# Two triangular inverses turned on chip, the first scan's sums in another bank, and six extra matmul instructions after each of three scan steps

## The chip, the cores and the metric

The kernel runs on the 8 cores of one Trainium2 chip, each core on four of the 32 images. The metric is the device time in microseconds (us) of the slowest core, as a median of several runs. Beside it stands one profiled execution, whose trace all rows below come from.

## The reference

An edge filter is followed by two transformer layers. The change sits in the attention of the second one, which is a gated delta rule over 256 tokens and 16 heads of 16 columns:

```python
q, k, v = (silu(short_conv(x @ W.T, conv)) for W, conv in ((Wq, conv_q), (Wk, conv_k), (Wv, conv_v)))
beta = sigmoid(x @ Wb.T)
q, k = l2norm(q), l2norm(k)
q = q * dk ** (-0.5)
def step(S, inp):                                   # one token
    q_t, k_t, v_t, b_t = inp
    v_new = (v_t - einsum('bhd,bhdm->bhm', k_t, S)) * b_t[..., None]
    S = S + einsum('bhd,bhm->bhdm', k_t, v_new)
    return S, einsum('bhd,bhdm->bhm', q_t, S)
o = o * rsqrt(mean(o * o) + EPS) * o_norm_w         # then @ Wo.T
```

It is followed by a mixture of 8 experts (top 2 of a softmax), computed for all tokens.

## The kernel before

All arithmetic of this stage is in fp32; TensorE runs a matmul of it as two instructions. The recurrence is done in chunks: 8 chunks of CH = 32 tokens for each of NB = 4 images. Within a chunk a unit triangular matrix of 32x32 for each head (128 such matrices an image, the "lanes") is inverted by substitution, elementwise, with one matrix to a partition: 31 steps, each a `multiply` (line 1516) and a `subtract` (line 1521). Image 0 is done on VectorE in the PSUM banks "pair"; image 1 on GpSimd in SBUF; images 2 and 3 together on VectorE in the four banks "ab" (`TOGETHER`). VectorE's 62 steps are called slots, and `FIRST_DVE` names the slots behind which it does something else.

The inverse is needed in another layout: `inv[n % 2]`, 128 rows by 32 matrices by 128 columns, zero but for four blocks of 32x32 on the diagonal of each. `store` on SyncE's queue writes the lanes to DRAM (line 1538), for the images in PSUM behind a copy by ScalarE (`y_out`, line 1746), and `place` reads them back, with row and matrix exchanged, in four DMAs an image (line 1550). `inv[1]` is the space of `k_head`, and is cleared by a memset on GpSimd in the middle of its substitution (line 1611). Images 2 and 3 use the tiles of images 0 and 1 again.

Then TensorE applies the inverse to the weighted keys and values (`apply`, line 1866, four parts an image, W0 to W3 and V0 to V3 in the plan), ScalarE and VectorE put even and odd heads together ("w" and "v", lines 1749 and 1630), and V is turned to tokens (`turn_v`, T, line 1880; copy "t", `v_tokens`, line 1642). Meanwhile TensorE computes the scores q k' in 32 matmuls (line 1841), into the banks "c" and "d" in turn, and ScalarE evicts each (line 1736) and builds the one-head copies of q between them (line 1729, eight copies twice an image). GpSimd masks them (line 1593). `FIRST_PE` and `FIRST_ACT` name the score behind which W, V, T of images 0 and 1, and their evictions, are done.

The scan goes over the images in two pairs, p = 0 and 1, in 14 steps each: `update` c (line 1911; the first one of a pair zeroes the bank with one matmul, line 1907), `new_state` on VectorE (line 1658, reading `p_S`), `predict` c + 1 (line 1893), `new_u` on VectorE (line 1653). `BESIDE` lists, step by step between commas, what each engine does behind that step: W, V, T, w, v, t of images 2 and 3 in the first scan; in the second O, K, e, n, q, R, r (output, its normalization and turning). Each engine walks that list in order and takes the entries that it knows. So no engine reorders: what waits, holds up what is behind it.

`p_S` is the bank "a0", part of "ab", for both scans, so the first `update` waits for `y_out(2)`:

```python
p_v, p_S, p_u = path.p_v, path.p_k, path.p_n          # banks a1, a0, c
...
    if p == 0:
        pe.wait_ge(s_y, Y_OUT[2])
```

Behind the scans come the projection, the normalization and the experts, on TensorE almost alone (lines 2255 and 2264).

## Time and profile before

| | us |
|---|---|
| median of 3 runs | 609.15 (608.66 to 638.3) |
| profiled execution | 606.38 |
| its span on the slowest core | 604.5 |
| spans of the eight cores | 600.7 to 604.5 |
| TensorE busy | 521.7 (86%) |
| VectorE busy | 347.9 (58%) |
| ScalarE busy | 204.2 (34%) |
| GpSimd busy | 170.6 (28%) |
| mean granted clock of TensorE, by core | 0.914 to 0.921 |

Busy times are sums over the span, for the slowest core. The granted clock is a share of 2.4 GHz; in this stage it is 1.00 or 0.50 (1.2 GHz). The 1.9 us between the span and the time of the profiled execution lie around the span.

### The profile page before, as it was taken

How to read it: one execution, taken by the hardware profiler on the slowest of the kernel's cores; microseconds unless marked ns; L12 is line 12 of the kernel's file. 1: busy time of each engine (PE TensorE's matmuls, PEld its weight loads, DVE VectorE, ACT ScalarE, POOL GpSimd, SP SyncE). 2: the span in 40 equal slices, each digit the busy share in tenths (PEclk: the TensorE clock that was granted, in tenths of full speed). 3: DMA queues.
4: the chain of work that ended last, by engine and by line, in shares of the span. 5: the costliest groups of instructions: out<-in, count | busy, mean ns of one | idle time of the engine just before them, and what ended most of it. 6: DMA issues, size and time to landing. Idle time of an engine off the chain costs nothing. (4 is left out here: it accounts for less than half of the span.)

```text
span 604.5 us, 9071 instructions; the slowest of 8 cores (600.7 to 604.5 us)
## 1 busy us (share of the span) xinstructions
PE 521.7 (86%) x3640; PEld 388.8 (64%) x3640; DVE 347.9 (58%) x774; ACT 204.2 (34%) x350; POOL 170.6 (28%) x196
## 2 busy tenths in 40 slices
PE   9999978898987977878868498788976999999997
PEld 7776645656655655656644154476855788888885
DVE  6153576854897377648799997335365233343422
ACT  0025324422613241243486768400013222222221
POOL 0200100308033601505277989930000220201100
PEclk9998899989999967977958779879799799999999
DMA  6602001000000000000054522242700000000000
GB/s 156 166 1 54 1 1 54 1 1 18 2 1 18 1 1 1 18 1 17 36 104 106 93 54 33 87 88 62 219 0 2 18 18 18 17 18 1 7 12 18
DMA packets 52443, 23.10 MB, mean 38 GB/s; under 512 B 38943, under 2 KB 50737, under 8 KB 52401
## 3 DMA queue, kind: packets, MB, share of 16 engines
q1 hardware_dynamic: 52180, 22.46, 14.9%
q8 instruction: 29, 0.48, 0.3%
q10 hardware_dynamic: 221, 0.06, 0.1%
q14 instruction: 13, 0.11, 0.1%
HBM read 16.22 MB, written 6.29 MB: 37 GB/s over the span
## 5 line engine op out<-in xcount | busy, mean ns | idle before, releaser
L2255 PE MATMUL m_pH<-lanes_then_lead_in,head_then_expert_weights 128*128 128x256 f32 x256 | 62.9, 390 | 0.0
L54 POOL TENSOR_TENSOR idle_pool<-idle_pool 1x1 f32<-1x1 f32 x14 | 4.8, 343 | 203.9 <-DVE ln_mv L784 202.3
L2264 PE MATMUL m_pY<-head_then_expert_weights,m_hid 128*128 128x256 f32 x256 | 60.3, 379 | 0.0
L2159 DVE SCALAR_TENSOR_TENSOR m_acc<-m_pY,m_gate,m_acc 128x256 f32<-128x256 f32 x56 | 24.5, 480 | 59.7 <-PE m_pY L2264 59.7
L2200 ACT ACTIVATE m_hid<-m_pH,m_bi 128x256 f32<-128x256 f32 x64 | 26.8, 469 | 82.4 <-PE m_pH L2255 82.4
L2255 PEld LDWEIGHTS m_pH<-lanes_then_lead_in,head_then_expert_weights 128*128 128x128 f32 x256 | 48.9, 195 | 7.7 <-issue 1.3
L2264 PEld LDWEIGHTS m_pY<-head_then_expert_weights,m_hid 128*128 128x128 f32 x256 | 48.5, 190 | 6.5
L818 DVE TENSOR_TENSOR att<-p_ab,causal 128x768 f32<-128x768 f32 x32 | 30.5, 952 | 29.5 <-PE p_ab L1200 29.5
L1593 POOL TENSOR_TENSOR d_qk_causal<-d_qk_causal,causal 128x512 f32<-128x512 f32 x32 | 39.3, 1304 | 0.0
L1200 PE MATMUL p_ab<-feats 64*128 64x256 f32 (+1 forms) x256 | 31.8, 370 | 6.7 <-DVE att L818 6.7
L1200 PEld LDWEIGHTS p_ab<-feats 64*128 64x128 f32 x256 | 23.6, 199 | 18.6 <-DVE att L818 9.0
L54 POOL TENSOR_TENSOR m_idle_pool<-m_idle_pool 1x1 f32<-1x1 f32 x4 | 0.7, 183 | 110.8 <-DVE m_mv L382 110.8
L1135 PE MATMUL p_c<-idle_pe 128*128 128x256 f32 x120 | 31.0, 401 | 0.0
L1040 ACT ACTIVATE fsq<-p_ab,sqscale 128x1024 f32<-128x1024 f32 x16 | 17.8, 1113 | 33.7 <-PE p_ab L1181 33.7
L1841 PE MATMUL p_d<-head_then_expert_weights,qkv_of_images 128*128 128x512 f32 x32 | 20.5, 727 | 6.9 <-ACT d_qk_causal L1736 6.6
L1729 ACT ACTIVATE head_then_expert_weights<-qkv_of_images,head_sum 128x256 f32<-128x256 f32 x64 | 26.3, 496 | 0.0
L1135 PE MATMUL p_ab<-idle_pe 128*128 128x256 f32 x96 | 26.0, 434 | 0.0
L1135 PEld LDWEIGHTS p_c<-idle_pe 128*128 128x128 f32 x120 | 22.1, 195 | 4.5 <-issue 0.2
L1135 PEld LDWEIGHTS p_ab<-idle_pe 128*128 128x128 f32 x96 | 20.6, 219 | 5.7 <-issue 2.4
L902 DVE SCALAR_TENSOR_TENSOR yc<-raw,cwh,yc 128x256 f32<-128x256 f32 x54 | 24.1, 516 | 0.0
L1334 PE MATMUL p_pair<-xT,w 128*128 128x256 f32 x96 | 22.9, 388 | 0.9 <-ACT xT L1101 0.7
L1841 PE MATMUL p_c<-head_then_expert_weights,qkv_of_images 128*128 128x512 f32 x32 | 18.7, 668 | 5.4 <-ACT d_qk_causal L1736 5.4
(280 smaller groups left out, 1062.6 us busy)
## 6 DMA issues: line engine op xcount, KB each, us to landing
head_then_expert_weights<-in_w_in SPq DMA_DIRECT2D x1, 2048.0 KB, 11.4
head_then_expert_weights<-in_w_dn SPq DMA_DIRECT2D x1, 2048.0 KB, 18.1
xin<-in_x SPq DMA_DIRECT2D x12, 132.0 KB
xin<-in_x SPq DMA_DIRECT2D x24, 65.0 KB
scr_lanes_k<-d_kk_of_chunks SPq DMA_DIRECT2D x3, 512.0 KB, 2.7
scr_h<-h SPq DMA_DIRECT2D x4, 256.0 KB, 2.2
lanes_then_lead_in<-scr_lanes_k SPq DMA_DIRECT2D x8, 128.0 KB, 3.6
d_squares<-scr_lanes_k SPq DMA_DIRECT2D x8, 128.0 KB, 3.7
```

Source lines behind the costliest of these rows:

```text
L818: nc.vector.tensor_tensor(att[:, w % 2, :, :], psc[:, :, 0:T + P], causal[:, :].unsqueeze(1).to_broadcast([P, 2, T + P]), ALU.mult).then_i ...
L902: last = nc.vector.scalar_tensor_tensor(yc[:, o, :], raw[:, o, k:k + T], cwh[:, o, k:k + 1], yc[:, o, :], ALU.mult, ALU.add)
L1135: mm(dst, idle_pe[:, T:T + P], idle_pe[:, 0:T], start=True, stop=True)
L1200: last = mm(psc[:, i, cols], feats[rows, 1, PAIR_OF[w], keys], feats[rows, 0, PAIR_OF[w], queries], start=True, stop=True)
L1334: last = mm(pf[:, r % 2, o * T:(o + 1) * T], w1[:, k, (2 * r + o) * P:(2 * r + o + 1) * P], xT3[:, k, :], start=(k == 0), stop=(k == CT - 1))
L1593: TT(heads, heads, causal[:, 0:P].unsqueeze(1).to_broadcast([P, GH, P]), ALU.mult).then_inc(s_mq, 1)
L1729: last = A(q_head[:, c, h, :], q[n][:, c, :], ACT.Copy, scale=head_sum[:, h:h + 1])
L1841: mm(bank_of(m)[:, :], k[n][:, c, half], q_head[:, c, h:h + GH, half], start=True, stop=True).then_inc(s_g, 1)
L2159: last = nc.vector.scalar_tensor_tensor(acc[:, t, :], pY[e % 2][:, t, :], gate[parity][:, t, e:e + 1], (acc if e else h3[parity])[:, t, :] ...
L2200: last = A(hid[:, e % 2, c, :], pH[e % 2][:, c, :], ACT.Gelu_apprx_tanh, bias=bi[:, e, c:c + 1])
L2255: last = mm(pH[e % 2][:, f, :], wi[:, e, c, f * P:(f + 1) * P], xT[parity][:, c, :], start=(c == 0), stop=(c == CT - 1))
L2264: last = mm(pY[e % 2][:, t, :], hid[:, e % 2, c, t * P:(t + 1) * P], wd[:, e, c, :], start=(c == 0), stop=(c == CT - 1))
```

## The change

1. The first scan's sums go to bank "d" (`p_S` becomes a list); the second scan's stay in "a0". The first `update` waits for the last score's eviction instead of `y_out(2)`.
2. `y_out(2)`, `y_out(3)`, their two stores and the eight placing DMAs are gone. Instead VectorE turns the blocks of 32x32 straight from PSUM (`turn_lanes`, "L2", "L3", 128x1024 each), and ScalarE copies the four blocks of an image to their places (`blocks`, "b2", "b3", four copies each of 32 partitions by 1024).
3. `inv[1]` is cleared by ScalarE (`clear_second`, 128x4096, behind score 9's eviction) instead of GpSimd.
4. The copies t0 and t1 go from VectorE to ScalarE (`tokens_out`); t2 and t3 stay.
5. W1, V1, T1 come behind scores 19, 21 and 25 instead of 21, 23 and 27, with VectorE's part two slots earlier.
6. In the first scan W, V, T of images 2 and 3 come one step earlier, and T3 ahead of the last `predict`.
7. `awake` ("y3" in the plan, behind steps 0, 1 and 2): three 128x256 matmuls of constants into a free bank, six instructions.

```diff
@@ -1369,7 +1369,8 @@
     TOGETHER = 2
-    Y_IN, Y_OUT = {2: 1, 3: 2}, {0: 3, 2: 4, 3: 5}
+    Y_IN, Y_OUT = {2: 1, 3: 2}, {0: 3}
+    CLEARED = 4
     assert QUADS * MB == P and CT * HB == H and GROUPS % CT == 0
@@ -1400,7 +1401,8 @@
         in_psum = {0: flat(banks["pair"][:, :, :]), 2: flat(banks["a"]), 3: flat(banks["b"])}
-        stored_from = [lane_k[0], lane_y[1], last_two[:, 0, :, :], last_two[:, 1, :, :]]
+        stored_from = [lane_k[0], lane_y[1]]
+        lanes_turned = {n: last_two[:, n - 2, :, :] for n in (2, 3)}
         lane_p = [sb("d_lane_products0", [P, 2 * (CH * CH // 4 + CH)]), sb("d_lane_products1", [P, CH * CH // 4 + CH])]
@@ -1414,12 +1416,13 @@
-        p_v, p_S, p_u = path.p_v, path.p_k, path.p_n
+        p_v, p_u = path.p_v, path.p_n
+        p_S = [banks["d"], path.p_k]
         both = [banks["pair"][:, 0, :], banks["pair"][:, 1, :]]
...
         p_o = [both, path.p_gram]
-        p_t = [p_S if n == NB - 1 else banks["d"] for n in range(NB)]
+        p_t = [path.p_k if n == NB - 1 else banks["d"] for n in range(NB)]
@@ -1429,10 +1432,12 @@
         s_one = sem("d_lane_y0_is_one")
-        s_y = sem("d_lane_y_moved")
+        s_y = sem("d_lane_y_moved_then_second_inverse_wide_cleared")
         s_inv = [sem(f"d_substitution_step{i}") for i in range(TOGETHER + 1)]
         s_yst = sem("d_lane_y_stored")
-        s_iw = [sem(f"d_inverse_wide{i}_loaded") for i in range(2)]
+        s_iw = sem("d_inverse_wide_loaded")
+        s_yT = sem("d_lane_y_turned")
+        s_block = sem("d_blocks_of_inverse_wide")
         s_wvp = sem("d_w_then_v_in_psum")
@@ -1462,16 +1467,16 @@
-        FIRST_PE = {11: ("W", 0), 13: ("V", 0), 16: ("T", 0), 21: ("W", 1), 23: ("V", 1), 27: ("T", 1)}
-        FIRST_ACT = {11: ("w", 0), 13: ("v", 0), 21: ("w", 1), 23: ("v", 1)}
-        FIRST_DVE = {43: ("w", 0), 46: ("v", 0), 48: ("t", 0), 53: ("w", 1), 56: ("v", 1), 58: ("t", 1)}
-        BESIDE = (",,,,W20 W21,W22 W23,V20 V21 w2,V22 V23,W30 v2 W31,T2 W32,t2 W33 V30,w3 V31,V32 V33,v3 T3 t3",
+        FIRST_PE = {11: ("W", 0), 13: ("V", 0), 16: ("T", 0), 19: ("W", 1), 21: ("V", 1), 25: ("T", 1)}
+        FIRST_ACT = {11: ("w", 0), 13: ("v", 0), 16: ("t", 0), 19: ("w", 1), 21: ("v", 1), 25: ("t", 1)}
+        FIRST_DVE = {43: ("w", 0), 46: ("v", 0), 51: ("w", 1), 54: ("v", 1)}
+        BESIDE = ("L2 b2 y3,L3 b3 y3,y3,W20 W21,W22 W23,V20 V21 w2,V22 V23,W30 v2 W31,T2 W32,t2 W33,V30 w3 V31,V32 V33,v3 T3,t3",
                   "O04 O00,O01,O02,O03,O14 O10 e0,O11 K0,O12 n0,O13,q0,e1 R0,K1 r0 n1,,q1,R1 r1")
...
         def works(text):
-            return [(w[0], *(int(i) for i in w[1:])) for w in text.split()]
+            return [("y", int(w[1:])) if w[0] == "y" else (w[0], *(int(i) for i in w[1:])) for w in text.split()]
@@ -1540,15 +1545,15 @@
-                sp.wait_ge(s_yst, 16 * (n + 1) if n < 2 else 16 * NB)
-                if n < 2:
-                    sp.wait_ge(s_eye, 5 + n)
+                sp.wait_ge(s_yst, 16 * (n + 1))
+                if n == 0:
+                    sp.wait_ge(s_eye, 5)
                 else:
-                    sp.wait_ge(s_wvp, 2 * (n - 1))
+                    sp.wait_ge(s_y, CLEARED)
                 for c in range(QUADS):
...
                     sp.dma_start(inv[n % 2][rows, :, rows], lanes_y[n, c].rearrange("m s t -> s m t")
-                                 ).then_inc(s_iw[n % 2], 16)
+                                 ).then_inc(s_iw, 16)
@@ -1568,10 +1573,6 @@
                 place(n)
-            for n in range(2, NB):
-                store(n)
-            for n in range(2, NB):
-                place(n)
@@ -1605,10 +1606,6 @@
                 subtract(pool, nc.gpsimd, ON_POOL, i)
-                if i == STEPS // 2:
-                    pool.wait_ge(path.s_kkp, NB)
-                    nc.gpsimd.memset(inv[1][:, :, :], 0.0).then_inc(s_eye, 1)
             for n in range(NB):
@@ -1625,6 +1622,12 @@
+            def turn_lanes(n):
+                if n == 2:
+                    dve.wait_ge(s_inv[TOGETHER], 2 * STEPS)
+                nc.vector.transpose(lanes_turned[n].rearrange("p m t -> p t m"), lane_y[TOGETHER][:, n - 2, :, :].rearrange(
+                    "p s t -> p t s")).then_inc(s_yT, 1)
             def odd_heads(dst, src):
@@ -1656,7 +1659,7 @@
                 TT(half_state[p] if c == QUADS - 1 else state[:, :, :],
-                   p_S[:, :].rearrange("p (g e) -> p g e", g=2 * CT),
+                   p_S[p][:, :].rearrange("p (g e) -> p g e", g=2 * CT),
                    same_head[:, :].unsqueeze(1).to_broadcast([P, 2 * CT, P]), ALU.mult).then_inc(s_S, 1)
@@ -1694,7 +1697,7 @@
-            DO = {"w": w_ready, "v": v_ready, "t": v_tokens, "s": scan, "e": o_ready, "n": o_var, "q": o_normed,
+            DO = {"w": w_ready, "v": v_ready, "t": v_tokens, "L": turn_lanes, "s": scan, "e": o_ready, "n": o_var, "q": o_normed,
                   "a": residual, "l": normed}
@@ -1741,9 +1744,25 @@
+            def blocks(n):
+                sc.wait_ge(s_yT, n - 1)
+                sc.wait_ge(s_wvp, 2 * (n - 1))
+                for i in range(QUADS):
+                    rows = slice(i * CH, (i + 1) * CH)
+                    A(inv[n % 2][rows, :, rows], lanes_turned[n][rows, :, :], ACT.Copy).then_inc(s_block, 1)
             def y_out(n):
-                sc.wait_ge(s_inv[min(n, TOGETHER)], 2 * STEPS)
+                sc.wait_ge(s_inv[n], 2 * STEPS)
                 A(stored_from[n].rearrange("p s t -> p (s t)"), in_psum[n], ACT.Copy).then_inc(s_y, 1)
+            def clear_second():
+                sc.wait_ge(path.s_kkp, NB)
+                A(inv[1], causal[:, 0:P].unsqueeze(1).to_broadcast([P, MB, P]), ACT.Copy, scale=0.0
+                  ).then_inc(s_y, 1)
+            def tokens_out(n):
+                sc.wait_ge(s_vTp, n + 1)
+                A(u[:, :, n, :], p_vT[n][:, :].rearrange("p (a c) -> p a c", a=NT), ACT.Copy).then_inc(s_v, 1)
@@ -1788,7 +1807,7 @@
-            DO = {"w": applied_w, "v": applied_v, "e": o_even, "n": o_out, "q": o_root, "r": o_turned,
+            DO = {"w": applied_w, "v": applied_v, "t": tokens_out, "b": blocks, "e": o_even, "n": o_out, "q": o_root, "r": o_turned,
                   "m": weigh, "x": turned}
@@ -1807,6 +1826,8 @@
                     y_out(0)
+                if m == GROUPS + 1:
+                    clear_second()
                 if n + 1 < NB:
@@ -1818,10 +1839,8 @@
                     DO[what](of)
-            y_out(2)
-            y_out(3)
             for what, *of in REST:
-                if what in DO:
+                if what in DO and what != "t":
                     DO[what](*of)
@@ -1846,11 +1865,14 @@
                     if i == 0:
-                        pe.wait_ge(s_iw[n % 2], 16 * QUADS * (n // 2 + 1))
+                        if n < 2:
+                            pe.wait_ge(s_iw, 16 * QUADS * (n + 1))
+                        else:
+                            pe.wait_ge(s_block, QUADS * (n - 1))
                         if n == 1:
...
                         elif n == 2:
-                            pe.wait_ge(s_y, Y_OUT[3])
+                            pe.wait_ge(s_yT, 2)
                         elif n == 3:
@@ -1874,7 +1896,7 @@
                 if n == 2:
-                    pe.wait_ge(s_y, Y_OUT[2])
+                    pe.wait_ge(s_yT, 1)
                 for c in range(CT):
@@ -1885,8 +1907,6 @@
                     pe.wait_ge(s_wv, 4 * p + 4)
-                if (p, c) == (0, 1):
-                    pe.wait_ge(s_qk, NB * GROUPS)
                 for j in range(2):
@@ -1901,14 +1921,14 @@
                     if p == 0:
-                        pe.wait_ge(s_y, Y_OUT[2])
+                        pe.wait_ge(s_qk, NB * GROUPS)
                     zeros = inv[0][rows, :, CH:2 * CH].rearrange("p (b m) t -> p b m t", b=2)[:, 0, :, :]
-                    mm(p_S[:, :], k_tok[2 * p][rows, a, 0:P], zeros, start=True, stop=True)
+                    mm(p_S[p][:, :], k_tok[2 * p][rows, a, 0:P], zeros, start=True, stop=True)
                 for j in range(2):
...
                         m = j * CT + g
-                        last = mm(p_S[:, m * P:(m + 1) * P], k_tok[2 * p + j][rows, a, g * P:(g + 1) * P],
+                        last = mm(p_S[p][:, m * P:(m + 1) * P], k_tok[2 * p + j][rows, a, g * P:(g + 1) * P],
                                   u[rows, a, 2 * p + j, g * P:(g + 1) * P], start=False, stop=True,
@@ -1981,11 +2001,16 @@
+            def awake(times):
+                for _ in range(times):
+                    mm(both[1][:, 0:T], ident[:, :], causal[:, 0:T], start=True, stop=True)
             def turn_x(n):
...
             DO = {"P": project, "X": turn_x, "W": apply_w, "V": apply_v, "T": turn_v, "s": scan,
-                  "O": output, "K": o_tokens, "R": turn_o}
+                  "O": output, "K": o_tokens, "R": turn_o, "y": awake}
             path.head_sums(pe, 2, sq)
```

## Rows read from the trace of the kernel before

**Rows 1.** The page, part 4: the chain that ended last, by engine.
```profile
PE 22%; DVE 0%; issue 0%
```

**Rows 2.** Timeline of TensorE, 350 to 406 us: start, duration, what, idle time before.
```profile
350.13 3.67 PE L1866 MATMUL p_pair<-d_inverse_wide,g_ak_and_bv 128*32 128x128 f32 x64 [0.81 <-DMA d_inverse_wide<-scr_lanes_y]
...
368.69 2.02 PE L1866 MATMUL p_pair<-head_then_expert_weights,g_ak_and_bv 128*32 128x128 f32 x64
...
385.95 1.09 PE L1907 MATMUL p_ab<-d_inverse_wide,g_k_tok 32*128 32x512 f32 x2 [1.69 <-ACT d_squares L1746]
...
388.72 1.91 PE L1893 MATMUL p_c<-d_state,qkv_of_images 128*32 128x128 f32 x8 [0.78 <-DVE d_state L1658]
391.40 2.07 PE L1911 MATMUL p_ab<-qkv_of_images,g_k_tok 32*128 32x128 f32 x8 [0.77 <-DVE qkv_of_images L1653]
...
403.18 1.16 PE L1911 MATMUL p_ab<-qkv_of_images,g_k_tok 32*128 32x128 f32 x8
...
405.16 1.04 PE L1893 MATMUL p_c<-lanes_then_lead_in,qkv_of_images 128*32 128x128 f32 x8
```

**Rows 3.** Windows: busy time of PE, PEld, DVE, ACT, POOL; granted clock; DMA.
```profile
362.00:366.00 4.00, 2.06 (x6) 0.76 (x6) 3.86 (x7) 3.33 (x8) 4.00 (x5) 1.00 0.91 133
...
382.00:386.00 4.00, 2.31 (x7) 0.68 (x5) 1.11 (x5) 3.12 (x6) 4.00 (x5) 1.00 0.00 0
...
388.00:390.00 2.00, 1.28 (x7) 1.07 (x8) 0.66 (x1) 0.00 (x0) 2.00 (x3) 0.58 0.62 246
...
402.00:404.00 2.00, 2.00 (x40) 1.80 (x32) 0.69 (x1) 0.69 (x1) 0.00 (x0) 1.00 0.00 0
...
418.00:420.00 2.00, 0.43 (x5) 0.28 (x4) 1.45 (x2) 0.04 (x1) 0.00 (x0) 1.00 0.09 4
...
422.00:424.00 2.00, 2.00 (x10) 1.65 (x9) 0.26 (x1) 0.00 (x0) 0.00 (x0) 0.62 1.04 304
```

**Rows 4.** Timeline of ScalarE, 367 to 387 us.
```profile
367.94 0.60 ACT L1736 ACTIVATE d_qk_causal<-p_d 128x512 f32<-128x512 f32 x1 [0.42 <-PE p_d L1841]
368.43 3.29 ACT L1729 ACTIVATE head_then_expert_weights<-qkv_of_images,head_sum 128x256 f32<-128x256 f32 x8
...
384.30 0.60 ACT L1736 ACTIVATE d_qk_causal<-p_c 128x512 f32<-128x512 f32 x1 [0.26 <-PE p_c L1841]
384.79 1.94 ACT L1746 ACTIVATE d_squares<-p_ab 128x1024 f32<-128x1024 f32 x2
```

**Rows 5.** Timeline of GpSimd, 337 to 341 us.
```profile
337.79 3.51 POOL L1611 MEMSET head_then_expert_weights<- 128x4096 f32 x1
```

**Rows 6.** Timeline of SyncE's DMA queue: the placing DMAs of images 1 and 2.
```profile
361.37 2.23 SPq L1550 DMA_DIRECT2D head_then_expert_weights<-scr_lanes_y  x4
...
389.81 3.03 SPq L1550 DMA_DIRECT2D d_inverse_wide<-scr_lanes_y  x4
```

**Rows 7.** Timeline of VectorE, 363 to 391 us.
```profile
363.41 0.68 DVE L1642 COPY qkv_of_images<-p_pair 128x512 f32<-128x512 f32 x1
...
372.81 0.75 DVE L1630 SCALAR_TENSOR_TENSOR qkv_of_images<-p_pair,parity,qkv_of_images 128x512 f32<-128x512 f32 x1 [2.11 <-ACT qkv_of_images L1749]
...
387.97 0.69 DVE L1658 TENSOR_TENSOR d_state<-p_ab,same_head 128x512 f32<-128x512 f32 x1 [4.73 <-PE p_ab L1911]
390.67 0.68 DVE L1653 TENSOR_TENSOR qkv_of_images<-qkv_of_images,p_c 32x512 f32<-32x512 f32 x1 [2.00 <-PE p_c L1893]
```

**Rows 8.** Groups by line and form: count, busy us, mean ns.
```profile
L1334 PE MATMUL p_pair<-xT,w 128*128 128x256 f32 x96 | 22.9, 388 | 0.9 <-ACT xT L1101 0.7 <-ACT raw L1109 0.2
...
L810 DVE TENSOR_TENSOR feats<-fsq,qk_then_one_head 128x1024 f32<-128x1024 f32 x8 | 10.8, 1346 | 0.3
```

**Rows 9.** Timeline of TensorE, 417 to 427 us, between the scans.
```profile
417.11 1.04 PE L1893 MATMUL p_c<-d_state,qkv_of_images 128*32 128x128 f32 x8
...
421.16 1.12 PE L1907 MATMUL p_ab<-d_inverse_wide,g_k_tok 32*128 32x512 f32 x2 [0.78 <-DVE qkv_of_images L1642]
...
426.50 1.27 PE L1893 MATMUL p_c<-d_state,qkv_of_images 128*32 128x128 f32 x5
```

## Prediction

> **What bounds the kernel now.** I read the page first: the chain that ended last is TensorE alone for 22% of the span, that is its last 133 us [rows 1]. So whatever is saved in the middle reaches the end one to one, provided TensorE's last stage simply starts sooner. Then I read TensorE's timeline where the change sits, from the 32 score matmuls (line 1841) to the end of the first scan. There TensorE isn't full. The scan is a loop through two engines: predict (line 1893), VectorE's subtraction (1653), update (1911), VectorE's masking (1658). Its first rounds are long: the first predict is at 388.72, the first real update at 391.40, and predict 4 comes only at 405.16 [rows 2], that is 5.5 us a round; from there predict 7 at 417.11 [rows 9] takes three rounds, 4.0 each. The windows say why: the granted clock is 1.00 until 386, 0.58 in 388 to 390, and back at 1.00 from 402; those are the 2.4 and 1.2 GHz levels, and the fall comes behind a stretch with TensorE busy 2.31 of 4.00 us [rows 3]. It happens again between the scans: busy 0.43 of 2.00 us, then 0.62 in 422 to 424. But 362 to 366, with 2.06 of 4.00, kept its clock [rows 3], so a gap doesn't always cost it. Ahead of the scan stands ScalarE: its last score eviction ends at 384.90, then it copies both last inverses out of PSUM in 1.94 us, and the first update starts at 385.95, when the first of these copies is done [rows 2, 4].
>
> **The change, part by part, against the profiled execution.**
>
> *W1, V1, T1 earlier on TensorE (behind scores 19, 21, 25 instead of 21, 23, 27).* Score 20 now stands behind W1, 2.02 us of matmuls [rows 2], so its eviction (367.94 now) and the eight copies of 3.29 us behind it [rows 4] come 1.9 us later. Two things are given back: w1's 0.57 of ScalarE time stood between those copies and the rest, and now stands ahead of them; T1's 0.43 no longer stands among the last scores but in a wait for an eviction. Last eviction: 384.90 + 1.9 - 0.57 - 0.43 = 385.8. W1 must be loaded by 366.8. Its DMAs are issued at 361.37 now, behind GpSimd's substitution; without the 3.51 us memset in the middle of that they go out at 357.9 [rows 5, 6], so there is cover even if they take some 5 us to land.
>
> *The clearing of the second inverse on ScalarE.* Nearest price: 1024 columns in 0.97 [rows 4], so 4096 in 3.5 to 3.9 us. It stands behind score 9's eviction. Queued behind it are the evictions of scores 10 and 11, which get 1 to 2 us late, and behind those w0. But TensorE has score 11 in the queue already and then waits for the first inverse until 350.13 and runs W0 for 3.67 us [rows 2]; w0 can't start before 353.8. Cost 0; without that cover up to 2 us.
>
> *t0 and t1 on ScalarE.* VectorE loses two copies of 0.68 [rows 7], ScalarE gains two. t0 falls in a gap of 0.7, t1 ahead of eviction 26, which waits for its matmul anyway. Cost 0 to 0.5. VectorE, which also loses part of its 2.11 us stall on w1 [rows 7], ends its substitution some 2 us sooner; but what comes next on it is new_state 0, for which it already waits 4.73 us [rows 7]. This alone gains nothing.
>
> *Sums in bank d.* The first update no longer waits for ScalarE's copy of the inverses, but for the last eviction: 385.8 instead of 385.95. The moved bank gains 1.0 and the later scores take 0.9 of it. With that, new_state 0 is at 387.87 (now 387.97 [rows 7]).
>
> *The six extra instructions (three 128x256 matmuls) after steps 0, 1 and 2.* Ninety-six such instructions fill 22.9 us [rows 8], 0.24 each, so 1.43 a group; at the low clock they would be up to 2.7. TensorE's free windows are the waits of 0.78 for VectorE [rows 2], so each group delays what follows by some 0.6. In exchange TensorE is busy from 385.8 without a break, where it had 2.0, then 1.9 of work with waits between, and I take the clock to stay up. Predict takes 1.04 instead of 1.91, and update 1.16 instead of 2.07 [rows 2].
>
> *The turning on VectorE and the block copies.* L2 and L3 move 1024 columns each. Bounds, if strides cost nothing: above, 1.35, as two tensors of 1024 columns multiplied; below, the 0.68 of a copy of 512 columns from PSUM [rows 7, 8], which half the columns cost. I take 1.25, near the row of the same length, less its second input. VectorE's wait between new_state 0 and new_u 1 is 2.00 [rows 7] and shrinks to about 1.7: hidden. ScalarE is idle then. Four copies of 32x1024 at 0.97 [rows 4] are 3.9 us: from 389.8 to 393.7, and the second set to 397.6. W20 wants its blocks at 395.05: 1.3 us of cover. W30 wants its own at about 403. What this takes out is the two stores and eight placing DMAs, of which the first set was issued only at 389.81 [rows 6]. On SyncE's queue the last two small loads move up with that; the experts' weights behind them still wait for V3. GpSimd's masks start 3.5 us sooner and wait for the evictions. Both cost nothing.
>
> *The new order, at the high clock* (a following step starts 1.07 after predict, 1.19 after update, 0.75 after VectorE's part began): predict 1 at 389.2 (behind the extra group), new_u 390.3, update 1 at 391.6, predict 2 at 394.05, W20 W21 to 396.1, update 2 at 396.1, W22 W23, predict 3 at 398.2, update 3 at 400.3, predict 4 at 402.4 instead of 405.16: **-2.8**. From predict 4 to predict 7 it is 11.95 now [rows 2, 9]. T3 now stands ahead of predict 7 and waits for new_state 6 and v3: predict 7 comes 3.1 after update 6 instead of 2.0, and two applied halves in the step before add 0.2: 13.25. From predict 7 to the second scan's first update it was 4.05 (417.11 to 421.16, with T3 in between [rows 9]); now only new_u 7 and t3 follow: 2.4. Second scan at 402.4 + 13.25 + 2.4 = 418.05: **-3.1**. Its steps aren't changed, and the chain behind it shifts with it. The profiled execution becomes 606.38 - 3.1 = 603.3. The median is 609.15, 2.8 above the profiled one, so the forecast is 609.15 - 3.1 = **606.0**.
>
> *A rule against the change.* L2 reads PSUM and writes SBUF with 128 bytes from one element to the next. All rows of VectorE above run along neighbouring elements, so no row here prices that. If such a step costs double, L2 takes 2.5: new_u 1 slips by 0.8, new_state 1 by another 1.3, W20 finds its blocks at 395.0, just in time.
>
> The Trainium skill, SBUF — State Buffer (section on the DMA port swizzle), says that consecutive accesses in one 16-byte line run at full bandwidth and each crossing pays a penalty; no run here shows it, and by it the doubled case above is the one to expect. The Trainium skill, VectorE: DVE Perf Modes (The three transpose paths), gives 311 ns for turning 128x128 of bf16; eight times that, an estimate for 1024 columns, is 2.5 us, by which the sum would be about -1.0.
>
> **The rivals.**
>
> *A. The forecast*: clock kept in the first scan, lost again between the scans, 606.0. For: between update 6 and the second scan TensorE still waits about 1.4 and 1.4 us.
>
> *B. The clock is kept there too.* For: TensorE's work there is spread over 4 us, not 0.43 of 2.00. Worth: from the first update (421.16) to predict 1 (426.50) it took 5.34 [rows 9]; at the high clock it is 2.0 of update, 1.1 of O04 and 0.6 of O00, 3.7. Predict 1 then takes 1.04 instead of 1.91. Together 2.5: 606.0 - 2.5 = 603.5.
>
> *C. Turning by strides is slow.* L2 and L3 at 2.5: +2.1, so 608.1. Only from about 3.4 us each would it eat the whole gain.
>
> *D. The other side, slower: the clock falls in spite of the extra groups.* Place: steps 0 to 3. Each extra group is then up to 2.7 against a wait of 0.78, so three of them add 1.9 each, 5.8; the first scan keeps its old half-clock lengths otherwise, and ends 0.3 sooner by the new order at its end: 609.15 + 5.5 = 614.7. It decides if the clock is lost before the first group and doesn't return until W20; below some 3 us at half clock the change still wins. Against: scores run until 385.1, and only 0.7 us is idle before the first update, where it was 1.69 [rows 2].
>
> *E. The change doesn't do what it says:* W20 waits for its blocks (copies of 1.5 us instead of 0.97, +1) or W1's earlier place delays the last scores more than reckoned (+1), so that about 1 is left: 608.
>
> **How the numbers follow.** A 0.40, B 0.20, C 0.14, D 0.06, E 0.20. The likeliest is A, 606.0. The range takes in B, C and E, with 1 to 2 us for the terms sized by nearest rows (the extra group 1.3 to 1.5, the last eviction 385.1 to 386.3): 601.5 to 610. D lies outside, and with it half of what E could hold. Two per cent, about what a measurement of this kernel can tell from no change, is 12 us; no case reaches 597, and 621 would need D twice over: faster 0.03, same 0.94, slower 0.03.
>
> **What the profile of the changed kernel would show.** Clock at 1.00 through 386 to 402; first update at 385.8 (within 0.7); predict 1 right behind the extra group, at 389.2; predict 4 at 402.4; the second scan at 418. L2 near 1.25, or near 2.5 if C. ScalarE's four copies at 0.97 each, W20 without a wait. TensorE's clock at 418 to 424 tells A from B. I'm wrong if the last eviction is later than 386.5, if turning takes over 3 us, or if the clock falls by 390.

## The result and the profile after

The changed kernel takes 607.11 us in the median of 16 runs, against 609.17 for the kernel before. The ratio is 0.9960, with a 95% interval of 0.9943 to 0.9978: 2.4 us less, with 1.3 to 3.5 in the interval. The forecast was 3.1 less, a median of 606.0. Runs in which one die lagged at a lower clock are left out of all ratios here; of the kernel called e9 they left too few for one.

The profiled execution doesn't show this gain at its slowest core. Its slowest core has a span of 606.3 us (604.5 before) and its fastest one 598.0 (600.7 before):

```profile
core 1: 598.0 us, clock 0.927
...
core 3: 606.3 us, clock 0.915
```

The mean of the eight spans fell by 1.3 us, from 603.0 to 601.6. The two profiled executions aren't typical either: 606.38 is near the lowest time of the kernel before (606.26), and 608.07 is one of the five highest of the changed one's 16. The spread between the cores is larger than the change. So I read this stage in all eight cores, not in the slowest one alone, and cut it at marks in TensorE's timeline. The means of eight cores, in us, are:

| | before | predicted | after |
|---|---|---|---|
| start of W0 to end of the last score | 33.20 | +0.9 | 36.67 |
| to the first update | 1.69 | -1.0 | 0.78 |
| to predict 4 | 19.26 | -2.6 | 16.62 |
| to the second scan's first update | 15.99 | -0.35 | 15.51 |
| to its last predict | 30.02 | 0 | 28.90 |
| to the router's first matmul (line 2231, after 2256) | 19.05 | 0 | 20.26 |
| sum | 119.21 | -3.1 | 118.74 |

The first scan and the way to the second gave what was reckoned, and the second scan 1.1 us more. The score stage in front of them took 3.5 us more instead of 0.9, and the end took 1.2 us more. In these two executions the stage is 0.5 us shorter in all; the table shows where single steps changed, and doesn't locate the 2.4 us of the medians.

The first scan on TensorE, the slowest core of the changed kernel (start, duration, what, idle time before):

```profile
390.67 1.09 PE L1927 MATMUL p_d<-d_inverse_wide,g_k_tok 32*128 32x512 f32 x2 [0.78 <-ACT d_qk_causal L1739]
...
392.58 1.56 PE L2007 MATMUL p_pair<-causal,ident 128*128 128x256 f32 x6
394.08 1.06 PE L1913 MATMUL p_c<-d_state,qkv_of_images 128*32 128x128 f32 x8
395.07 1.56 PE L2007 MATMUL p_pair<-causal,ident 128*128 128x256 f32 x6
396.56 1.15 PE L1931 MATMUL p_d<-qkv_of_images,g_k_tok 32*128 32x128 f32 x8
...
406.89 1.04 PE L1913 MATMUL p_c<-lanes_then_lead_in,qkv_of_images 128*32 128x128 f32 x8
```

Against [rows 2]: the wait in front of the first update is 0.78 instead of 1.69, with ScalarE's eviction as its releaser instead of the copy of an inverse. TensorE goes from one thing to the next without a wait, predict takes 1.06 instead of 1.91 and update 1.15 instead of 2.07. Predict 1 comes 3.41 us after the first update (3.4 was reckoned, from 385.8 to 389.2; 2.77 before), and predict 4 after 16.2 instead of 19.3.

VectorE in the same stretch of the same core, with the same columns:

```profile
392.69 0.69 DVE L1661 TENSOR_TENSOR d_state<-p_d,same_head 128x512 f32<-128x512 f32 x1 [8.41 <-PE p_d L1931]
393.30 1.95 DVE L1628 STREAM_TRANSPOSE d_squares<-p_ab 128x1024 f32<-128x1024 f32 x1
395.28 0.68 DVE L1656 TENSOR_TENSOR qkv_of_images<-qkv_of_images,p_c 32x512 f32<-32x512 f32 x1
395.99 1.97 DVE L1628 STREAM_TRANSPOSE d_squares<-p_ab 128x1024 f32<-128x1024 f32 x1
398.00 0.69 DVE L1661 TENSOR_TENSOR d_state<-p_d,same_head 128x512 f32<-128x512 f32 x1
```

ScalarE in the same core, the clearing, the last eviction and then the block copies:

```profile
345.67 3.62 ACT L1760 ACTIVATE head_then_expert_weights<-causal 128x4096 f32<-128x4096 f32 x1
...
389.93 0.60 ACT L1739 ACTIVATE d_qk_causal<-p_c 128x512 f32<-128x512 f32 x1 [0.29 <-PE p_c L1860]
395.29 4.29 ACT L1752 ACTIVATE d_inverse_wide<-d_squares 32x1024 f32<-32x1024 f32 x4 [4.76 <-DVE d_squares L1628]
399.60 4.29 ACT L1752 ACTIVATE head_then_expert_weights<-d_squares 32x1024 f32<-32x1024 f32 x4
```

Where [rows 7] show a wait of 2.00 in front of new_u 1, there is none left: a turning takes 1.95, and new_u starts right behind it. By the distance from predict 1 it is 1.20 against the usual 1.07, so 0.13 late; new_state 1 is 0.25 late, which the extra group behind update 1 covers. The block copies take 1.07 each, and W20 finds its blocks at 399.58, just in time. Clearing costs ScalarE 3.62.

The clock, in windows of the same core (busy PE, PEld, DVE, ACT, POOL; granted clock; DMA):

```profile
350.00:354.00 4.00, 3.30 (x64) 3.10 (x64) 3.79 (x7) 0.26 (x1) 3.37 (x9) 0.50 0.00 0
...
366.00:370.00 4.00, 3.79 (x16) 1.39 (x19) 2.84 (x5) 2.08 (x5) 4.00 (x4) 0.58 0.29 93
...
382.00:386.00 4.00, 3.32 (x5) 1.38 (x6) 2.07 (x7) 2.67 (x6) 4.00 (x4) 0.71 0.00 0
...
392.00:394.00 2.00, 2.00 (x12) 1.52 (x11) 1.31 (x2) 0.00 (x0) 2.00 (x3) 1.00 0.00 0
...
396.00:400.00 4.00, 4.00 (x33) 3.09 (x33) 2.66 (x2) 3.90 (x5) 0.00 (x0) 1.00 0.00 0
...
424.00:426.00 2.00, 2.00 (x12) 1.74 (x10) 0.69 (x1) 0.00 (x0) 0.00 (x0) 0.67 1.07 245
...
452.00:454.00 2.00, 2.00 (x10) 1.40 (x9) 0.95 (x2) 0.27 (x1) 0.00 (x0) 0.50 0.03 8
```

Where [rows 3] have 0.58 at 388 to 390, the first scan now has 1.00. But in this core the clock is still low at W0 (350 to 354), falls twice more in the score stage, again between the scans (at 424, so later in the second scan than before, where 422 to 424 had 0.62), and at 452.

### The profile page after: what moved, and what is told of

It reads as the page before. It is cut to its first block and busy times, and to the rows that moved or that the text cites. A ratio compares the mean times of both kernels' runs of the same rounds, so it can differ in the third digit from the quotient of the medians.

```text
span 606.3 us, 9105 instructions; the slowest of 8 cores (598.0 to 606.3 us)
## 1 busy us (share of the span) xinstructions
PE 526.2 (87%) x3658; PEld 389.3 (64%) x3658; DVE 350.6 (58%) x774; ACT 215.1 (35%) x359; POOL 167.2 (28%) x195
## 5 line engine op out<-in xcount | busy, mean ns | idle before, releaser
L818 DVE TENSOR_TENSOR att<-p_ab,causal 128x768 f32<-128x768 f32 x32 | 30.5, 952 | 31.3 <-PE p_ab L1200 31.1
L1040 ACT ACTIVATE fsq<-p_ab,sqscale 128x1024 f32<-128x1024 f32 x16 | 17.8, 1115 | 35.2 <-PE p_ab L1181 35.2
L1860 PE MATMUL p_d<-head_then_expert_weights,qkv_of_images 128*128 128x512 f32 x32 | 22.2, 783 | 6.3 <-ACT d_qk_causal L1739 6.0
L1860 PE MATMUL p_c<-head_then_expert_weights,qkv_of_images 128*128 128x512 f32 x32 | 22.1, 779 | 5.3 <-ACT d_qk_causal L1739 5.3
L1334 PE MATMUL p_pair<-xT,w 128*128 128x256 f32 x96 | 24.6, 409 | 0.9 <-ACT xT L1101 0.7
```

Of the source, the lines that this page charges most:

```text
L818: nc.vector.tensor_tensor(att[:, w % 2, :, :], psc[:, :, 0:T + P], causal[:, :].unsqueeze(1).to_broadcast([P, 2, T + P]), ALU.mult).then_i ...
L1334: last = mm(pf[:, r % 2, o * T:(o + 1) * T], w1[:, k, (2 * r + o) * P:(2 * r + o + 1) * P], xT3[:, k, :], start=(k == 0), stop=(k == CT - 1))
L1860: mm(bank_of(m)[:, :], k[n][:, c, half], q_head[:, c, h:h + GH, half], start=True, stop=True).then_inc(s_g, 1)
```

## The experiments

Every kernel changes one thing in the changed kernel, if nothing else is said. Ratios are to the kernel before, with 95% intervals; the changed kernel has 0.9960 (0.9943 to 0.9978). The stretches are those of the table above, in means of eight cores.

| | ratio | score | gap | to predict 4 | to 2nd scan | 2nd scan | end |
|---|---|---|---|---|---|---|---|
| e1 old points | 0.9966 (0.9936-0.9997) | 34.77 | 0.78 | 17.62 | 16.17 | 29.26 | 20.31 |
| e2 no extra matmuls | 1.0055 (1.0032-1.0078) | 35.20 | 0.78 | 19.37 | 15.51 | 28.92 | 19.84 |
| e3 before, with extra | 0.9992 (0.9965-1.0019) | 34.34 | 1.70 | 17.78 | 16.00 | 29.74 | 20.35 |
| e4 clearing on GpSimd | 0.9996 (0.9973-1.0018) | 37.91 | 0.78 | 16.81 | 15.84 | 29.07 | 20.26 |
| e5 a group between the scans | 0.9959 (0.9929-0.9989) | 35.96 | 0.78 | 16.82 | 15.51 | 29.00 | 20.99 |
| e6 score gaps filled | 0.9952 (0.9923-0.9982) | 34.67 | 0.78 | 16.62 | 16.13 | 29.34 | 20.34 |
| e7 all gaps filled | 0.9965 (0.9930-1.0000) | 33.62 | 0.78 | 17.82 | 15.87 | 28.89 | 18.77 |
| e8 turning with other strides | one run | 36.53 | 0.78 | 16.83 | 15.51 | 28.95 | 20.23 |
| e12 gaps filled, t on VectorE | one run | 33.59 | 0.78 | 17.84 | 15.84 | 28.95 | 19.68 |

**e1: W1, V1, T1 where they were.**

```diff
-FIRST_PE = {..., 19: ("W", 1), 21: ("V", 1), 25: ("T", 1)}
+FIRST_PE = {..., 21: ("W", 1), 23: ("V", 1), 27: ("T", 1)}
```

> The changed kernel with W1, V1, T1 and their evictions back behind scores 21, 23 and 27 (VectorE's part behind slots 53 and 56); all else as changed. From the start of W0 to the end of the last score, the mean of the eight cores was 33.2 us before and 36.7 after. Theory 1 (the earlier place holds up score 20's eviction and the copies behind it, and the longer gap in front of score 26 lets the clock fall): the stretch goes back to 33 to 34.5, and the time falls by 1.5 to 3 us against the changed kernel. Rival (the 3.6 us clearing and the two copies added to ScalarE cost it): the stretch stays at 36 to 37, the time within 0.7 us of the changed kernel.

The score stage went from 36.67 to 34.77, a little above the 33 to 34.5 of theory 1; the time didn't fall (0.9966 beside 0.9960). The stage is noisy, as other kernels that share it word for word show: 36.67, 35.20 (e2), 35.96 (e5) and 36.53 (e8), in the mean 36.1. By that mean the earlier place costs 1.3 us. Where the clock is at 1.00 from W0 to the last score it costs as much: 34.04 in core 1 of the changed kernel against 32.75 and 32.86 in cores 0 and 2 of e1.

The gain went elsewhere: seven of e1's eight cores needed 17.8 us from the first update to predict 4, where six of eight needed 16.2 in the changed kernel, although the program of that stretch is the same. Core by core it looks like one fall that comes in either of two places. In the changed kernel cores 0, 2, 3, 4, 6 and 7 have a low clock right behind score 26, and these six keep it in the first scan; cores 1 and 5 keep it behind score 26 and lose it at the scan's first group. e5 and e8 have the same program on TensorE up to predict 4. Of the 24 cores of the three kernels, 17 fall behind score 26, and 16 of these keep the clock in the first scan; the other seven all lose it there. Core 1 of the changed kernel, in two windows behind its score 26 and at its first group (columns as above):

```profile
376.00:380.00 4.00, 4.00 (x9) 1.53 (x10) 1.35 (x5) 2.81 (x6) 4.00 (x4) 1.00 0.00 0
...
384.00:386.00 2.00, 2.00 (x7) 1.61 (x7) 1.63 (x2) 0.00 (x0) 2.00 (x3) 0.55 0.00 0
```

Moving T1 back takes away the wait behind which the first of these falls comes (no core of e1 falls there), and in seven of eight cores the other one comes instead. What links the two these runs don't show.

**e2: the extra matmuls left out.**

```diff
-BESIDE = ("L2 b2 y3,L3 b3 y3,y3,W20 W21,...
+BESIDE = ("L2 b2,L3 b3,,W20 W21,...
```

> The changed kernel without the extra matmuls; all else as changed. From the first update to predict 4 the mean of the eight cores was 19.3 us before and 16.6 after. Theory 1 (the extra matmuls keep TensorE's clock up, and that is most of the gain of this stretch): clock at 0.50 between the first predict and W20, the stretch at 18 to 19.5, the time 1.5 to 3 us above the changed kernel. Rival (the new order and the earlier blocks give the gain, the extra matmuls cost 0.6 each and save as much): the stretch at 16 to 17, the time within 0.7 us.

Theory 1 holds in the stretch, and the loss in time is larger than its 1.5 to 3 us. Without the extra matmuls the kernel is slower than before, by 0.55%, and the stretch to predict 4 is back at 19.37. TensorE's rows in core 0 of e2, from the first predict on:

```profile
386.43 1.10 PE L1913 MATMUL p_c<-d_state,qkv_of_images 128*32 128x128 f32 x8 [0.78 <-DVE d_state L1661]
389.01 2.07 PE L1931 MATMUL p_d<-qkv_of_images,g_k_tok 32*128 32x128 f32 x8 [1.47 <-DVE qkv_of_images L1656]
391.87 1.27 PE L1913 MATMUL p_c<-d_state,qkv_of_images 128*32 128x128 f32 x5 [0.78 <-DVE d_state L1661]
```

The granted clock of the same core, in a window of it (columns as above):

```profile
388.00:392.00 4.00, 2.21 (x9) 1.91 (x10) 3.59 (x4) 3.65 (x4) 3.71 (x5) 0.50 0.01 4
```

The clock is gone by the first real update, and with no extra group as cover the turning itself shows: 1.47 of wait in front of the update instead of 0.77 [rows 2]. The ratio moved by 0.95%, or 5.8 us, of which this stretch holds 2.8. The rest isn't located; the profiles are of one execution each.

**e3: the extra matmuls alone, in the kernel before.**

```diff
-BESIDE = (",,,,W20 W21,...
+BESIDE = ("y3,y3,y3,,W20 W21,...
```

> The kernel before with nothing but the extra matmuls behind scan steps 0, 1 and 2. Theory 1: the stretch from the first update to predict 4 falls from 19.3 to 16.5 to 17.5 us if the placing DMAs of image 2 (issued at 389.8, landed some 4 to 5 us later) are in time for W20, and the time falls by 2 to 3 us, as much as or more than the whole change gave. Rival (the gap of 1.7 us in front of the first update, which this kernel still has, lets the clock fall before the extra matmuls start): the clock at 0.50 from about 387 or 388 in most cores, each group takes up to 2.6, the stretch is 18 to 21, the time is 0 to 2 us above the kernel before.

Between the two: 17.8 us in all eight cores, so 1.5 less than before, and no gain in time that can be told from none (0.9992). So the extra matmuls are needed (e2) and aren't enough; which of the other parts goes with them wasn't tried one by one. The rival's mechanism is there, but short: the first group runs at half clock, 2.93 us, and the second one already at full. In this kernel that happens in every core; in the changed kernel, whose wait ahead of the first update is 0.78 instead of 1.70, it happened in two of eight. The stretch then takes 17.8 instead of 16.2. TensorE's rows in core 1 of e3:

```profile
390.44 2.93 PE L1989 MATMUL p_pair<-causal,ident 128*128 128x256 f32 x6
393.30 1.21 PE L1893 MATMUL p_c<-d_state,qkv_of_images 128*32 128x128 f32 x8
394.43 1.56 PE L1989 MATMUL p_pair<-causal,ident 128*128 128x256 f32 x6
```

Core 1 of the changed kernel, one of its two:

```profile
384.26 2.93 PE L2007 MATMUL p_pair<-causal,ident 128*128 128x256 f32 x6
387.12 1.29 PE L1913 MATMUL p_c<-d_state,qkv_of_images 128*32 128x128 f32 x8
```

The shorter wait isn't all of it, since e1, e7 and e12 have the same 0.78 and lost the clock there in seven, eight and eight cores. They are, like e3, kernels in which no core falls behind score 26.

e3 shows one thing more. Up to the first scan its program is that of the kernel before, and yet in three of its cores the clock is low until over 5 us after the start of W0 and falls again behind the wait of 1.94 us in front of score 18, which every kernel without filled gaps has. Their score stages take 36.3 to 36.4 us instead of 32.5 to 34.1 in the other five. In the kernel before no core did so, in the changed one two did. TensorE's row of score 18 in core 1 of e3:

```profile
365.85 1.64 PE L1841 MATMUL p_d<-head_then_expert_weights,qkv_of_images 128*128 128x512 f32 x2 [1.94 <-ACT d_qk_causal L1736]
```

**e4: GpSimd clears the second inverse again.**

```diff
-                if m == GROUPS + 1:
-                    clear_second()
...
+                if i == STEPS // 2:
+                    nc.gpsimd.memset(inv[1][:, :, :], 0.0).then_inc(s_eye, 1)
```

> The changed kernel with the second inverse cleared by GpSimd in the middle of its substitution again. Theory 1 (ScalarE's 3.6 us of clearing is hidden behind the wait for the first inverse; GpSimd's inverse is needed late enough either way, at W1): image 1's lanes are placed 3.5 us later, landing at about 366 to 368 against W1 at 367 to 369: the stretch from W0 to the last score changes by 0 to +1.5 us, the time by 0 to +1. Rival (the clearing on ScalarE is what made the score stretch longer): the stretch falls from 36.7 to 34 or less, the time falls by 1.5 to 3 us.

Theory 1 holds for the stage (37.91, 1.2 more); the loss in time is larger than the 0 to 1 us that it gave: 0.36%, or 2.2 us, with intervals that overlap a little. In four of eight cores W1, early as it is now, waits 0.5 to 2.4 us for its blocks. TensorE's row of W1 in core 5 of e4:

```profile
367.61 2.02 PE L1889 MATMUL p_pair<-head_then_expert_weights,g_ak_and_bv 128*32 128x128 f32 x64 [2.03 <-DMA head_then_expert_weights<-scr_lanes_y]
```

So W1's earlier place needs the clearing on ScalarE. It doesn't follow that the two gain something together: e1, with the clearing and without the earlier W1, has the time of the changed kernel.

**e5: a group between the scans.**

```diff
-V32 V33,v3 T3,t3"
+V32 V33,v3 T3,t3 y3"
```

> The changed kernel with one more group of three extra matmuls behind the last predict of the first scan, in the wait of 1.5 us for new_u 7 and t3. In the changed kernel the clock still falls at about 425, 1.8 us a core's O04, and the second scan's first update to its last predict is 28.9 us in all cores. Theory (the clock is lost to the gap of 1.4 and 1.5 us between the scans): the clock stays at 1.00 through 424 to 430, the stretch falls to 27 to 28 and the time by 1 to 1.5 us. Rival (the fall comes from the stretch before, or the fourth group of 1.5 us delays the second scan's first update by as much as it saves): the stretch at 28.5 to 29.5, the time within 0.7 us of the changed kernel, whose ratio to before was 0.996.

Undecided, and instructive. In four cores the second scan took 27.5 to 27.7, in the other four 29.6 to 30.8, in the mean 29.00. Core 1 shows what theory had in mind, with O04 (line 1946) at 1.16 instead of 1.81 and nowhere a wait between:

```profile
413.21 1.06 PE L1913 MATMUL p_c<-d_state,qkv_of_images 128*32 128x128 f32 x8
414.20 1.56 PE L2007 MATMUL p_pair<-causal,ident 128*128 128x256 f32 x6
415.77 1.12 PE L1927 MATMUL p_ab<-d_inverse_wide,g_k_tok 32*128 32x512 f32 x2
...
417.72 1.16 PE L1946 MATMUL p_pair<-qkv_of_images,lanes_then_lead_in 128*128 128x128 f32 x8
```

But a clock saved here was lost further on: the end took 21.1 us in seven cores instead of 20.2. The time is the changed kernel's.

**e6 and e7: the other gaps.** e6 puts a group behind score 17 and behind T1, where TensorE waits 1.94 us for ScalarE. e7 has these, one ahead of W0, one between the scans and five single matmuls at the second scan's end.

```diff
+                if m == 17:
+                    awake(3)
...
                         turn_v(n)
+                        if n == 1:
+                            awake(3)
```

> The changed kernel with two more groups of three extra matmuls in the score stage: behind score 17 and behind T1, where TensorE waits 1.94 us each for ScalarE's eight one-head copies. Theory (the score stage is 2 us longer than reckoned because the clock falls in these two gaps in most cores): W0 to the last score at 34 to 34.5 in all cores, with the clock at 1.00 from the end of W0, instead of 34.0 to 39.2 with a mean of 36.7; the time falls by 1.5 to 3 us. Rival (the stage is longer by ScalarE's queue, whatever the clock): it stays at 36 to 37 in the mean.

> Both of these, one more group in the wait for the first inverse ahead of W0, and one, two and two extra matmuls in steps 9, 11 and 12 of the second scan. Theory: in each stretch the clock stays up: score stage 32.5 to 34, first scan to predict 4 at 16.2, second scan 27 to 28, from its last predict to the router's matmul 18.6 instead of 20.3 us; in all 4 to 7 us below the changed kernel. Rival (extra matmuls in the way of the scan's own steps, or a lower clock for all cores by more power): each stretch gains less than 0.5 us, the time within 1 us of the changed kernel.

The score stage behaved much as theory said, the time didn't. e6 took it from 36.1 to 34.7 in the mean, 33.5 to 36.2 by core, where 34 to 34.5 in all was expected; its two cores above 36 have a low clock until over 5 us after the start of W0, and the gap ahead of W0 is one that e6 leaves open. e7 fills that too and took the stage to 33.5 to 33.9 in every core, and e7's end fell from 20.3 to 18.8. Its second scan stayed at 28.89, where 27 to 28 was expected (two cores had 27.7). From W0 to the router e7 needs 115.8 us, 3 less than the changed kernel, and its profiled execution has a slowest core of 600.1. Yet its median is that of the changed kernel within the intervals. In nine of its eleven runs in the ratio the slowest core stands at 604.4 to 609.0, with a mean granted clock of 0.912 to 0.923, while most others of the same run are at 597 to 600 and about 0.93; in the other two no core is above 603. What such a core does in between was in no profile of e7. It had its own loss, too: in all eight cores the first group of the scan ran at half clock. TensorE in core 0 of e7:

```profile
385.13 1.24 PE L1931 MATMUL p_d<-qkv_of_images,g_k_tok 32*128 32x128 f32 x8
386.30 2.93 PE L2007 MATMUL p_pair<-causal,ident 128*128 128x256 f32 x6
389.16 1.09 PE L1913 MATMUL p_c<-d_state,qkv_of_images 128*32 128x128 f32 x8
```

**e8: the strides of the turning.**

```diff
-                nc.vector.transpose(lanes_turned[n].rearrange("p m t -> p t m"), lane_y[TOGETHER][:, n - 2, :, :].rearrange(
-                    "p s t -> p t s")).then_inc(s_yT, 1)
+                src = lane_y[TOGETHER][:, n - 2, :, :]
+                if n == 2:
+                    nc.vector.transpose(lanes_turned[n], src).then_inc(s_yT, 1)
+                else:
+                    nc.vector.transpose(lanes_turned[n].rearrange("p m t -> p t m"), src).then_inc(s_yT, 1)
```

> The changed kernel with other strides in the turning, which puts the elements of the last two inverses in wrong places: L2 reads and writes neighbouring elements, L3 reads neighbouring elements and writes 128 bytes apart. In the changed kernel both read and write 128 bytes apart and take 1.95 and 1.97 us. Theory (the stride costs, as rival C had it): L2 at 1.1 to 1.3 us, L3 between. Rival (turning costs about 1.9 ns a column however it is read): both at 1.9 to 2.0.

L2 (line 1630) neither reads nor writes with a stride, L3 (line 1632) writes with one. VectorE's groups by line and form of e8 (busy us, mean ns of one, idle before):

```profile
L1632 DVE STREAM_TRANSPOSE d_squares<-p_ab 128x1024 f32<-128x1024 f32 x1 | 1.9, 1940 | 0.0
L1630 DVE STREAM_TRANSPOSE d_squares<-p_ab 128x1024 f32<-128x1024 f32 x1 | 1.2, 1239 | 0.0
```

The changed kernel, which strides on both sides, has 1.94 to 1.98. So the strided write to SBUF costs 0.70 us of 1024 columns, and a strided read of PSUM beside it nothing more; a strided read with a flat write wasn't tried.

**e9 and e10: turned early.** Both inverses are turned right behind the substitution, W20 comes two steps earlier, two extra groups go, and one matmul each stands behind the last three steps; e10 has the filled gaps besides.

```diff
-BESIDE = ("L2 b2 y3,L3 b3 y3,y3,W20 W21,...,v3 T3,t3"
+BESIDE = ("b2 b3 y3,W20 W21,...,v3 T3,t3 y1,y1,y1"
...
+            for n in range(2, NB):
+                turn_lanes(n)
```

> The changed kernel with both inverses turned right behind VectorE's substitution, where it waits 8.4 us, instead of inside the first two scan steps. The blocks are then copied right behind the last score eviction, W20 and all behind it come two steps earlier, the extra groups behind steps 1 and 2 are gone (their room is taken by W20 to W23), T3 is no longer waited for, and one matmul each stands behind steps 11, 12 and 13. Theory (the first scan is bound by its loop of TensorE and VectorE plus what stands in the way: two groups of 0.6 and the wait of 1.4 us for T3): first update to the second scan's first update 29.5 to 30.5 us instead of 32.1, the time 1.5 to 2.5 us below the changed kernel. Rival (W20 waits for ScalarE's copies, 4.3 us that start only at the last eviction, and the clock falls in that wait or at the list's empty end): 31.5 to 33 us, the time within 1 us.

> The same, with the extra matmuls of the score stage's three gaps and of the second scan's end. Theory: score stage 33.6 as with all gaps filled, first to second scan 29.5 to 30.5, from the second scan's last predict to the router's matmul 18.6 instead of 20.3: in the profile 5 to 6 us from W0 to the router below the changed kernel, in the time 3 to 5 us. Rival (as with all gaps filled, where 3 us less in this stage of the profile came with no less time): the time within 1 us of the changed kernel, by lower clocks elsewhere or by more spread between the cores.

e9 has no ratio, so its time is open. In cores 4 to 7 of its profile the first scan takes 30.8 us in three cores, 0.9 less than the 31.7 of the changed kernel's six clean cores, and the second one 29.4 to 30.1 instead of 28.9. T3 still waits 1.44 us, for v3 behind new_state. e10 gave 1.0008 (0.9970 to 1.0046): no better than the kernel before, and not the 3 to 5 us of its theory. Its score stage took the 33.6 us that was expected and its end 18.95 (18.6 expected), but from the first to the second scan's first update it needed 33.8 us in the mean instead of 29.5 to 30.5, with the clock lost at the first group in all eight cores. What else cost it time wasn't located.

**e11 and e12: the parts of the score stage, with its gaps filled.** e11 is the changed kernel with the gaps filled and e1's points, e12 with the gaps filled and t0 and t1 on VectorE. The edit of e12, beside the filled gaps:

```diff
-FIRST_ACT = {..., 16: ("t", 0), 19: ("w", 1), 21: ("v", 1), 25: ("t", 1)}
-FIRST_DVE = {..., 51: ("w", 1), 54: ("v", 1)}
+FIRST_ACT = {..., 19: ("w", 1), 21: ("v", 1)}
+FIRST_DVE = {..., 48: ("t", 0), 51: ("w", 1), 54: ("v", 1), 56: ("t", 1)}
```

> The changed kernel with the three gaps of the score stage filled, and W1, V1, T1 back behind scores 21, 23, 27. With the clock held, the score stage took 33.6 us with W1 behind score 19. Theory (at a constant clock the earlier place costs what was reckoned, 0.9): 32.6 to 32.9 in all cores. Rival (the place costs nothing at a constant clock): 33.4 to 33.8.

> The changed kernel with the three gaps filled and t0 and t1 copied by VectorE again. Theory (the copies on ScalarE cost 0 to 0.5, since they fall in waits): score stage 33.1 to 33.7 instead of 33.6. Rival (they are the whole of what the stage grew by at a constant clock): 32.3 to 32.8.

e11's stage took 33.6 to 33.8 in all cores, as the rival said, but it can't tell: with T1 behind score 27 the group behind T1 no longer falls into the gap, and its 1.5 us stand in the way of the last scores. e1's clean cores answer that question: 1.2 to 1.3 us at full clock. e12's 33.59 is the same as the 33.63 of e7 with the copies on ScalarE: they cost nothing, and they save nothing.

## Why the prediction was right, and where it was not

The range (601.5 to 610) and the sign held; 3.1 us was forecast, 2.4 measured (1.3 to 3.5), and the median is 607.11 instead of 606.0. Yet two of the prediction's own signs of being wrong came: in the slowest core the last eviction ends at 390.53 instead of before 386.5 (W0 starts there at 350.70, only 0.6 later than in the slowest core before), and in cores 1 and 5 the clock fell in the first scan. By its steps:

- **The end of the chain in TensorE, savings passed on**: held in kind, and the end itself was wrong in size. From the second scan's last predict to the router it is 20.26 instead of 19.05, because the clock falls near the last predict in every core (at 452 in core 3). "Its steps aren't changed" was true, and their clock was. This loss and the second scan's gain belong together: the kernel before has both in one core, core 3, with 28.92 and 20.21 us, beside the changed kernel's 28.90 and 20.26, and the two stretches together take 49.1 before and 49.2 after. The clock at 452 to 454 in core 3 of the kernel before:

```profile
452.00:454.00 2.00, 2.00 (x10) 1.78 (x8) 0.05 (x1) 1.21 (x2) 0.00 (x0) 0.50 0.03 8
```

The same window in its core 5, one of the seven others:

```profile
452.00:454.00 2.00, 1.71 (x14) 1.30 (x13) 0.87 (x2) 1.07 (x2) 0.00 (x0) 1.00 0.00 0
```

- **W1's earlier place, +0.9**: this is the term that failed in size. The score stage grew by 3.5 us in the two profiles, and by about 2.3 in the mean of the profiles that share its program (36.1 of four kernels, against 33.8 of before and e3). Where the clock held, the cost was nearer the reckoned one: 34.0 in core 1 of the changed kernel, all of it at 1.00, against 32.4 in the same core before and 32.8 in e1's clean cores, so 1.2 to 1.3 for the place and about 0.4 for the rest. The queue did as worked out: in front of score 26 TensorE waits 1.94 for ScalarE's copies, where it waited 0.77. The prediction priced that longer wait as time and not as a clock. In six cores of the changed kernel the clock falls behind it, as in five of e2 and e5 and six of e4 and e8, which have the same wait; in the kernel before, e1 and e3, where it is shorter, and in e6 and e7, where it is filled, no core falls there. This is what rival E had as its second half, the last scores delayed by more than reckoned. But not all of the 3.5 us is this term: of the low clocks of core 3, at 39.2, only the one at 382 to 386 lies behind score 26. The low clock at W0 and the fall at 366 to 370, behind score 18, come in e1 and e3 too, without the earlier place. And the fall behind score 26 is paid back in part: the cores that have it keep the clock in the first scan, where it would have cost 1.6. Score 26 in core 1 of the changed kernel:

```profile
375.90 1.13 PE L1860 MATMUL p_d<-head_then_expert_weights,qkv_of_images 128*128 128x512 f32 x2 [1.94 <-ACT d_qk_causal L1739]
```

The same score in core 1 of the kernel before:

```profile
374.58 1.12 PE L1841 MATMUL p_d<-head_then_expert_weights,qkv_of_images 128*128 128x512 f32 x2 [0.77 <-ACT d_qk_causal L1736]
```

The other terms:

- **Clearing on ScalarE, 0**: right, 3.62 us with its cover; e4 shows that it brings W1's blocks in time, which matters only with W1's earlier place.
- **t0 and t1 on ScalarE, 0 to 0.5**: 0 (e12).
- **Sums in bank d, -1.0**: the wait ahead of the first update fell by 0.91.
- **The extra groups, 1.43 each, clock kept**: 1.56 each, kept in six of eight cores. In the other two rival D came for the length of one group, at 2.93 us, and cost 1.6. e2 shows that without them the change is a loss, e3 that they alone are no gain.
- **Turning 1.25, copies 0.97**: 1.95 and 1.07. Rival C's mechanism was there at half its size, and its cost on the path is 0.13 us, since new_u 1 was the only one held up that mattered. The Trainium skill, SBUF — State Buffer (section on the DMA port swizzle), was right that leaving the 16-byte line costs, for the write: 1.94 against 1.24 us. The estimate of 2.5 us drawn from the Trainium skill's page VectorE: DVE Perf Modes (The three transpose paths) was twice the 1.24 of the plain case.
- **Predict 4 after 16.6, second scan after 15.65 more**: 16.62 and 15.51. That 16.62 meets the forecast is luck: it is the mean of six cores at 16.22 and two at 17.81, and no core took 16.6.
- **The clock between the scans, A against B**: it fell, as in A, but later, and the second scan is 1.1 us shorter, near half of B's gain; the end took that back.

So what the steps of the profiles leave over against the forecast is the score stage, 1.4 us beyond it by the mean of the kernels that share its program (2.6 in the changed kernel's own profile); the end's 1.2 and the second scan's 1.1 cancel. With that the sum would be about 1.7 us less instead of 3.1, and the medians say 2.4, with 1.3 to 3.5. The forecast lies within the interval, but the profiles don't show that it does so for the reasons given.

## What to carry to other kernels

A longer wait of a half-idle TensorE has two prices, its length and the clock behind it, and the second one (1.6 us here for a group of six instructions and what is next) comes in some cores and not in others; give such a term a range of its own. Matmuls put into the waits keep the clock in the stretch where they stand, and this change gains nothing without them, nor they without the rest of it. But filling every gap only moved the falls. So a stage that a change made shorter proves little until the stages behind it are read in the same cores: here a fall saved behind score 26 mostly came back in the first scan, and what the second scan gained the end lost. When the spread between the cores is larger than the effect, read every core, stage by stage, before you believe a profile.

## What the runs showed of the hardware

- One and the same program in one stretch keeps its clock in six of eight cores in one kernel and in one of eight in another (changed kernel and e1), with the same wait of 0.78 us in front of it. It goes with what the clock did earlier: of 24 cores with the same program on TensorE up to there (changed kernel, e5, e8), 16 of the 17 with a low clock behind score 26 kept it in the first scan, and the other seven all lost it. What links the two isn't settled by these runs, and e6 doesn't follow it: no core falls behind score 26, and six of eight keep the clock in the scan.
- A wait of 1.94 us in front of score 26 was followed by a low clock in 28 of 40 cores (changed kernel, e2, e4, e5, e8); the shorter one (0.77 in core 1 of the kernel before) in none of 24 (before, e1, e3). The wait alone doesn't decide it: the same 1.94 in front of score 18 was followed by a low clock in none of eight cores of the kernel before, two of the changed one, four of e1 and three of e3.
- VectorE turns 128x1024 of fp32 in 32x32 blocks in 1.24 us from PSUM to SBUF, in 1.94 with a write stride of 128 bytes; a read stride of 128 bytes in PSUM beside it adds nothing (1.94 to 1.98).
- ScalarE copies 32 partitions by 1024 columns in 1.07 us, no less than 128 partitions by 1024, 0.97 [rows 4].
